# Decoding moved from the feed-forward into the attention heads, scaling of the exponentials moved to ScalarE

### Which function is being tuned?

```python
# x [4,512,512], ctx_1024 [4,512,256]; 16 heads of 128; feed-forward of 4096
def attention(x):                       # Wq, Wk, Wv, Wo
    q, k = rope(heads(x @ Wq)), rope(heads(x @ Wk))
    s = where(causal, -1e30, q @ k.T / sqrt(128))
    return merge(softmax(s) @ heads(x @ Wv)) @ Wo

def cross(x):                           # query and key come from the context
    q, k = ctx_1024 @ xWq.T + bq, ctx_1024 @ xWk.T + bk
    return x @ softmax(q @ k.T).T       # mixes the 512 features of a token

def dequant(packed, scales):            # int32 words, two 4-bit codes in the low byte
    idx = stack([packed & 15, packed >> 4 & 15], -1).reshape(N, -1)
    return (LUT[idx].reshape(N, K // 32, 32) * scales[:, :, None]).reshape(N, K)

def ffn(x):
    gate, up = x @ dequant(gate).T, x @ dequant(up).T
    return (gelu_tanh(gate) * up) @ dequant(down).T

x = x + attention(layernorm(x)); x = x + cross(layernorm(x)); x = x + ffn(layernorm(x))
```

### What does the change do?

All 16 chunks of codes are decoded in heads 1 to 14: in a head, the three operations of separate stand before the masking and the two of combine after it; in heads 11 and 12 a second chunk is decoded at the end of the head. The results of all chunks are kept. The codes come to the device as bytes instead of int32 words, so ScalarE packs nothing. The multiplication of the exponentials by their inverse sums goes from VectorE to ScalarE, behind the exponentials. The first chunk's scaled weights are made in heads 13, 14 and 15 instead of 10, 11 and 12. Scales of gate and up are laid out so that one row of 256 serves four parts, and those of down are loaded once. The features of the last norm are permuted by the transposes instead of by the norm's own operation.

```diff
+BLOCKS = D // BLK
...
+RING = 4
+LAST_DECODED = 12
...
+DECODED = {s: (s - 1,) for s in range(1, 11)}
+DECODED.update({11: (10, 11), 12: (12, 13), 13: (14,), 14: (15,)})
...
-        codes = place("codes", [P, 3 * D], I32)
-        packed = place("packed", [P, 2, 3 * D], U8)
-        bits = place("bits", [P, 3, 3 * D // 4], I32)
-        value = place("value", [P, 2, 2, 3 * D], FP8)
-        scales = [place("scales0", [P, 3 * D], F32), None]
+        value_at = cursor[0]
+        value = place("value", [P, NF, 3, 2, D], FP8)
+        value_end = cursor[0]
+        packed = place("packed", [P, RING, 3 * D], U8)
+        bits = place("bits", [P, 3, D // 4], I32)
+        scales_gu, scales_dn = place("scales_gu", [P, 2, 2 * FW], F32), place("scales_dn", [P, D], F32)
         w_hi, w_lo = [None, None], [None, None]
-        early_at = cursor[0]
...
-        FIRST_WEIGHTS = (10, 11, 12)
+        FIRST_WEIGHTS = (13, 14, 15)
...
             def ffn_codes(d):
-                needs(sp, s_pack, d)
-                sp.dma_start(codes[:, :], codes_in[d]).then_inc(s_codes, 16)
-
-            def ffn_scales(d, part):
-
-                if d == 1:
-                    sp.wait_ge(s_wqk_lo, H)
+                needs(sp, s_dec, d - RING + 1)
+                sp.dma_start(packed[:, d % RING, :], codes_in[0, d]).then_inc(s_codes[d % RING], 16)
+
+            def ffn_scales(d):
+
                 if d >= 2:
-                    sp.wait_ge(s_wf, nth_unit(d - 2, part + 1))
-                cols = (slice(0, 2 * D), slice(2 * D, 3 * D))[part]
-                src = scales_in[d, :, cols].unsqueeze(1).broadcast_to([SCALE_ROWS, WORDS_PER_SCALE, cols.stop - cols.start])
-                sp.dma_start(scales[d % 2][:, cols], src).then_inc(s_scales[part][d % 2], 16)
+                    sp.wait_ge(s_wf, nth_unit(d - 2, 1))
...
-                elif u == 9:
-                    ffn_codes(0)
-                    ffn_scales(0, 0)
-                    ffn_scales(0, 1)
-                if u in (13, 14, 16):
-                    ffn_codes((13, 14, 16).index(u) + 1)
-            for d in range(1, NF):
-                ffn_scales(d, 0)
-                if 3 < d + 1 < NF:
-                    ffn_codes(d + 1)
-                ffn_scales(d, 1)
+                for d in DECODED.get(u - 2, ()):
+                    ffn_codes(d)
+                if u == 14:
+                    ffn_scales(0)
+                    ffn_scales(1)
...
+                src = xn[:, n % 2, :].rearrange("q (c p) -> q c p" if n < TT + QT else "q (p c) -> q c p", c=KC)
                 for c in range(KC):
-                    last = pe.transpose(dst[:, c * P:(c + 1) * P], xn[:, n % 2, c * P:(c + 1) * P], ident[:, :])
+                    last = pe.transpose(dst[:, c * P:(c + 1) * P], src[:, c, :], ident[:, :])
...
+            def normalise(u):
+                for i, (_, cols) in enumerate(SCORES):
+                    act.wait_ge(s_inv, 2 * u + i + 1)
+                    act.activation(prob[:, cols], prob[:, cols], ACT.Copy, scale=sm_inv[:, i:i + 1]).then_inc(s_prob, 1)
...
-            def pack_codes(d):
-                act.wait_ge(s_codes, 16 * (d + 1))
-                needs(act, s_dec, d - 1)
-                low = codes[:, :].bitcast(U8).rearrange("p (n four) -> p n four", four=4)[:, :, 0]
-                copy(packed[:, d % 2, :], low, s_pack)
...
                 softmax(s)
+                normalise(s)
                 if s + 2 < H:
                     hi_of_query_key_weights(s + 2)
                 hi_of_output_weights(s + 2)
-                if s in (8, 11, 12):
-                    pack_codes((8, 11, 12).index(s))
                 if s in FIRST_WEIGHTS:
...
             softmax(H - 1)
+            normalise(H - 1)
+            hi_of_ffn(0, 2)
...
-                if f + 4 < NF:
-                    pack_codes(f + 4)
...
             def mask_and_maxima(u):
 
-                needs(dve, s_exp, 2 * u)
+                needs(dve, s_prob, 2 * u)
...
-            def normalise(u):
-                for i, (_, cols) in enumerate(SCORES):
+            def inverse_sums(u):
+                for i in range(2):
                     dve.wait_ge(s_exp, 2 * u + i + 1)
                     dve.reciprocal(sm_inv[:, i:i + 1], sm_sum[:, i:i + 1]).then_inc(s_inv, 1)
-                    dve.wait_ge(s_inv, 2 * u + i + 1)
-                    dve.tensor_scalar(prob[:, cols], prob[:, cols], sm_inv[:, i:i + 1], None, ALU.mult).then_inc(s_prob, 1)
...
+            def coded(d):
+                word = packed[:, d % RING, :].bitcast(I32).rearrange("p (w c) -> p w c", w=3)
+                return word, *(value[:, d, :, nib, :].bitcast(I32) for nib in range(2))
+
             def separate(d):
-                word = packed[:, d % 2, :].bitcast(I32)
-                dve.wait_ge(s_pack, d + 1)
+                word, low, high = coded(d)
+                dve.wait_ge(s_codes[d % RING], 16 * (d // RING + 1))
                 needs(dve, s_dec, d)
-                dve.tensor_scalar(bits[:, 0, :], word, NIBBLE_SIGN, 4, ALU.bitwise_and, ALU.logical_shift_left)
-                dve.tensor_scalar(bits[:, 1, :], word, NIBBLE_MAG, 2, ALU.bitwise_and, ALU.logical_shift_left)
-                dve.tensor_scalar(bits[:, 2, :], word, HIGH_MAG, 2, ALU.bitwise_and, ALU.logical_shift_right).then_inc(s_bits, 1)
+                dve.tensor_scalar(low, word, NIBBLE_SIGN, 4, ALU.bitwise_and, ALU.logical_shift_left)
+                dve.tensor_scalar(bits[:, :, :], word, NIBBLE_MAG, 2, ALU.bitwise_and, ALU.logical_shift_left)
+                dve.tensor_scalar(high, word, HIGH_MAG, 2, ALU.bitwise_and, ALU.logical_shift_right).then_inc(s_bits, 1)
 
             def combine(d):
-                word = packed[:, d % 2, :].bitcast(I32)
-                low, high = (value[:, d % 2, nib, :].bitcast(I32) for nib in range(2))
-                if d >= 2:
-                    dve.wait_ge(s_wf, nth_unit(d - 2, 2))
+                word, low, high = coded(d)
                 dve.wait_ge(s_bits, d + 1)
-                dve.tensor_tensor(low, bits[:, 0, :], bits[:, 1, :], ALU.bitwise_or)
-                dve.scalar_tensor_tensor(out=high, in0=word, scalar=HIGH_SIGN, in1=bits[:, 2, :],
+                dve.tensor_tensor(low, low, bits[:, :, :], ALU.bitwise_or)
+                dve.scalar_tensor_tensor(out=high, in0=word, scalar=HIGH_SIGN, in1=high,
                                          op0=ALU.bitwise_and, op1=ALU.bitwise_or).then_inc(s_dec, 1)
...
             def weights(chunk, w):
-                cols = slice(w * D, (w + 1) * D)
+                src, dst = value[:, chunk, w, :, :], w_f[:, w, :, :]
                 dve.wait_ge(s_dec, chunk + 1)
-                dve.wait_ge(s_scales[w // 2][chunk % 2], 16 * (chunk // 2 + 1))
+                if w < 2:
+                    dve.wait_ge(s_scales_gu[chunk % 2], 16 * (chunk // 2 + 1))
+                    src, dst = (a.rearrange("p n (i c) -> p (n i) c", i=2) for a in (src, dst))
+                    factor = scales_gu[:, chunk % 2, w * FW:(w + 1) * FW].unsqueeze(1).broadcast_to([P, 4, FW])
+                else:
+                    dve.wait_ge(s_scales_dn, 16)
+                    factor = scales_dn[:, :].unsqueeze(1).broadcast_to([P, 2, D])
                 if chunk > 0:
                     dve.wait_ge(s_fw_lo, nth_unit(chunk - 1, w))
                 else:
                     dve.wait_ge(s_wv_lo, KC * NG)
-                    dve.wait_ge(s_v, TT * (NG - 1))
-                if chunk == 1:
                     dve.wait_ge(s_v, TT * NG)
-                dve.scalar_tensor_tensor(out=w_f[:, w, :, :], in0=value[:, chunk % 2, :, cols], scalar=FP4_AS_FP8,
-                                         in1=scales[chunk % 2][:, cols].unsqueeze(1).broadcast_to([P, 2, D]),
+                dve.scalar_tensor_tensor(out=dst, in0=src, scalar=FP4_AS_FP8, in1=factor,
                                          op0=ALU.mult, op1=ALU.mult).then_inc(s_wf, 1)
...
                     lo_of_context(s - 1)
+                for d in DECODED.get(s, ())[:1]:
+                    separate(d)
                 mask_and_maxima(s)
+                for d in DECODED.get(s, ())[:1]:
+                    combine(d)
                 if s in FIRST_WEIGHTS:
                     weights(0, FIRST_WEIGHTS.index(s))
-                normalise(s)
+                inverse_sums(s)
...
-                if s in (9, 11, 12):
-                    separate((9, 11, 12).index(s))
-                    combine((9, 11, 12).index(s))
+                for d in DECODED.get(s, ())[1:]:
+                    separate(d)
+                    combine(d)
...
-                if f + 3 < NF:
-                    separate(f + 3)
...
-                    combine(f + 3)
```

More of the change, by code:

```diff
@@ L40 @@
 BLK = 32
-WORDS_PER_SCALE = BLK // 2
-SCALE_ROWS = P // WORDS_PER_SCALE
+BLOCKS = D // BLK
+ROWS_PER_BLOCK = P // BLOCKS
+SCRATCH = 1024
+RING = 4
+LAST_DECODED = 12
 EPS = 1e-5
-SCRATCH = 1024
 NEG = -1e30
@@ L82, with decoder_layer @@
 UNITS += [(NF - 1, 2)]
```

(99 more changed lines are left out.)

1 line of the change is left out of this document (removed).

### What does the profiler show before the change?

How to read it: one execution, slowest core, us unless ns; L and a number is a source line. 1 busy time by engine, 2 the same in 40 slices (tenths; PEclk the granted TensorE clock), 3 DMA queues, 4 the chain that set the end, 5 groups by cost and what they waited for, 6 DMA issues and landing times.

```text
span 395.2 us, 5955 instructions; the slowest of 8 cores (392.2 to 395.2 us)
## 1 busy us (share of the span) xinstructions
PE 357.1 (90%) x2114; PEld 307.5 (78%) x2114; DVE 324.1 (82%) x657; ACT 200.7 (51%) x329; POOL 84.6 (21%) x55
## 2 busy tenths in 40 slices
PE   7699799999999999999999989899888888888896
PEld 4278687887888877887777779798888877777785
DVE  0977767786876768898777889999999999999962
ACT  1566245544655753576445526655555555555430
POOL 0226441344444323664331000000000000000000
PEclk9989979999999999999999999899999999999999
DMA  6971721533271225231331006555556556552001
GB/s 195 271 210 46 214 74 43 106 108 107 79 212 41 70 82 159 80 119 41 109 140 49 0 2 166 165 163 153 158 157 155 159 158 154 154 157 79 24 2 53
DMA packets 15757, 45.60 MB, mean 115 GB/s; under 512 B 1648, under 2 KB 2416, under 8 KB 15728
## 3 DMA queue, kind: packets, MB, share of 16 engines
q1 hardware_dynamic: 15728, 45.23, 39.8%
HBM read 44.70 MB, written 0.52 MB: 114 GB/s over the span
## 4 chain that ended last, share of the span: by engine, by line
PE 44%; DVE 32%; issue 16%; DMA 3%; ACT 2%; SPq 2%; DVEq 0%
PE bank L383 12%; PE bank L385 11%; PE bank L384 11%; DVE w_lo L952 6%; DVE w_f L945 6%; DMA wqk_raw<-wqk_in 3%; DVE g_lo L1072 2%; DVE gated L1065 2%; DVE value L931 2%; PE bank L441 2%; DVE value L930 2%; PE bank L481 1%; PE bank L462 1%; PE bank L465 1%; PE bank L463 1%
## 5 line engine op out<-in xcount | busy, mean ns | idle before, releaser
L383 PE MATMUL bank<-xT,w_hi 128*128 128x256 f32 x252 | 70.6, 280 | 0.0
L385 PE MATMUL bank<-xT,w_lo 128*128 128x256 f32 x252 | 70.4, 279 | 0.0
L384 PE MATMUL bank<-xT,w_hi 128*128 128x256 f32 x252 | 70.3, 279 | 0.0
L642 ACT ACTIVATE w_hi<-w_f 128x1024 fp32r<-128x1024 f32 x48 | 50.5, 1055 | 33.3 <-DVE w_f L945 32.4
L347 POOL TENSOR_TENSOR wh_lo<-wqk_raw,wh_hi 128x1024 fp32r<-128x1024 f32 x16 | 39.2, 2448 | 102.7 <-ACT wh_hi L642 102.7
L945 DVE SCALAR_TENSOR_TENSOR w_f<-value,scales 128x1024 f32<-128x1024 fp8e4 x48 | 57.5, 1223 | 2.4
L952 DVE TENSOR_TENSOR w_lo<-w_f,w_hi 128x1024 fp32r<-128x1024 f32 x45 | 53.7, 1219 | 0.3 <-ACT w_hi L642 0.3
L383 PEld LDWEIGHTS bank<-xT,w_hi 128*128 128x128 f32 x252 | 47.3, 188 | 0.6
L384 PEld LDWEIGHTS bank<-xT,w_hi 128*128 128x128 f32 x252 | 47.2, 187 | 0.6
L385 PEld LDWEIGHTS bank<-xT,w_lo 128*128 128x128 f32 x252 | 47.4, 188 | 0.0
L383 PE MATMUL bank<-xT,wh_hi 128*128 128x256 f32 (+1 forms) x128 | 44.1, 344 | 0.2 <-DVE xT L854 0.2
(11 more groups left out here) (120 smaller groups left out, 813.5 us busy)
## 6 DMA issues: line engine op xcount, KB each, us to landing
codes<-codes_in SPq DMA_DIRECT2D x16, 768.0 KB, 7.7
wqk_raw<-wqk_in SPq DMA_DIRECT2D x16, 512.0 KB, 3.7
scales<-scales_in SPq DMA_DIRECT2D x16, 512.0 KB
wv_raw<-wv_in SPq DMA_DIRECT2D x16, 256.0 KB, 6.3
wo_raw<-wo_in SPq DMA_DIRECT2D x16, 256.0 KB, 3.9
scales<-scales_in SPq DMA_DIRECT2D x16, 256.0 KB
cx<-ctx_in SPq DMA_DIRECT2D x2, 256.0 KB, 3.4
x<-x_in SPq DMA_DIRECT2D x2, 256.0 KB, 6.0
```

Source lines behind the costliest of these rows:

```text
L383: pe.matmul(dst, hi, rhi, start=first, stop=False)
L384: pe.matmul(dst, hi, rlo, start=False, stop=False)
L385: return pe.matmul(dst, lo, rhi, start=False, stop=last)
L642: act.activation(dst, src, ACT.Copy).then_inc(done, 1)
```

### How long did it take before?

| what | value |
|---|---|
| median of 3 runs | 399.56 us (398.19 to 399.65) |
| the profiled execution's own time | 397.05 us |
| its span | 395.2 us (slowest core) |
| TensorE busy | 357.1 us, 90% |
| VectorE busy | 324.1 us, 82% |
| ScalarE busy | 200.7 us, 51% |
| GpSimd busy | 84.6 us, 21% |
| DMA | 45.60 MB, mean 115 GB/s |
| idle of TensorE ahead of the first product of down, until the low part of the gated values | 16.9 us |

### What was expected?

The prediction took TensorE to limit the heads and VectorE the feed-forward. From 399.56 us it took 18.5 for the feed-forward, then added 1 for the heads and 1.5 for the last head: about 383.5 us, range 378 to 390.

### Faster or slower?

The edit saved 4.1% of the run time.

The changed kernel took 383.34 and 382.34 us, and the ratio to the kernel before is 0.9593 (95% interval 0.9553 to 0.9633): 399.56 × 0.9593 = 383.3 us. Two more of its executions, of 396.66 and 397.77 us, in which one die had its clock lowered, and one such of the kernel before, of 412.56 us, are left out of all that follows. The profiled execution took 383.34 us, with a span of 381.5 us on its slowest core.

A forecast was written before the change was run, and what follows sets the result against it.

The forecast's parts named there:

- TensorE as the next limit: Feed-forward: with 1.76 us of decoding gone, VectorE needs about 8.25 us a chunk, below TensorE's 8.57, so TensorE limits.
- TensorE's need at 8.57 us a chunk: Feed-forward: TensorE alone would need about 8.57 us a chunk, from 34.30 us busy for four chunks.
- the gain at 18.5 us: Feed-forward: 1.4 to 1.45 us come off each of the 13 chunks that decoded, about 18.5 us.
- the smaller DMA traffic is worth nothing: Whole kernel: fewer DMA bytes gain nothing, as the DMA share is 0.55 in the feed-forward and nothing waits.
- the heads 0 to 2 us for decoding: Heads: about 1.76 us of decoding in each of 14, mostly hidden behind TensorE's work; 0 to 2 us lost.
- the last head 1.5 us: Last head: a weight product before its reciprocals and a ScalarE rounding after them, with nothing to hide behind, cost 1.5 us.
- a relief of 0.84 us a head to VectorE: Heads: normalising, 0.42 us twice a head, leaves VectorE for ScalarE, so VectorE gains only a net 0.9 us a head.
- The way to 404 us: Heads: longer path from scores to probabilities stops TensorE 1.4 us or more each, losing 22 us; slower outcome's chance 0.03.

### Why was the prediction right in its sign and time, and where its terms missed?

The main cause: in the feed-forward VectorE was the limit, at 10.0 us a chunk, and 13 chunks each carried five decoding operations on it. With those operations alone left out of the kernel before, and packing, int32 codes and all transfers kept, the feed-forward went from 149.3 to 128.7 us on the cores whose clock stayed up and the time from 399.1 to 379.2 us. With them put back into the changed kernel it went from 128.7 to 154.6 us and the time to 404.3 us; 5.1 us of that are a slower layout of what two of the operations write.

- The prediction had TensorE as the next limit, after 1.76 us a chunk came off VectorE. That was right: TensorE was busy 40.00 of 40 us, and its wait for the low part of the gated values fell from 16.9 to 1.0 us.
- It sized TensorE's need at 8.57 us a chunk, from 34.30 us of busy time for four chunks, and so the gain at 18.5 us. The gain was under-sized. A full TensorE does 285 matmuls in 40 us, which is 8.42 us a chunk, and 13 × (10.0 - 8.42) = 20.5 us; 20.6 were measured. The busy time of a TensorE that still waits is too long a measure: the first product of down, behind the wait, lasted 425 ns on average before and 396 after, which is 0.11 of the 0.15 us a chunk.
- It said that the smaller DMA traffic is worth nothing, as nothing waits. In the feed-forward this held: with ScalarE packing and a DMA share of 0.65 the chunks ran at the same 285 matmuls in 40 us. It left out that the first decoding, now in head 1, waits for its codes: 0.6 us on two cores and 2.3 to 3.6 us on six, the two slowest among them. The mean of heads 0 and 1 grew by 0.8 us only, as before the change the clock fell there on four cores.
- It charged the heads 0 to 2 us for decoding, mostly hidden. Heads 0 to 14 took 176.7 us instead of 174.9. That is inside, but not where it was looked for: heads 2 to 12, with 13 of the 16 decodings, gained 1.0 us, mostly from head 9, where a decoding at the end of the head had gone. Two heads lost. For TensorE head 13 grew by 1.1 us: the combining of a chunk (about 1 us) and a weight product (1.22 us) both stand ahead of the inverse sums, ScalarE waits 1.33 us for them and has three roundings to do before the copy of the turned probabilities, and TensorE waits 1.82 us for that copy. Either one alone does no such harm: without the decoding the head took 10.2 us, with the weight product behind the inverse sums 10.0, as before the change. Head 14 grew by 0.95 us: the last chunk is separated ahead of its masking, and one of these operations took 1.07 us instead of 0.35 beside a GpSimd subtraction. Without the decoding this head too took 10.0 us. The prediction had priced the weight product in the last head alone, and no meeting with GpSimd.
- It charged the last head 1.5 us. This was under-sized: the stretch from there to the feed-forward grew by 2.1 us on five cores and by 3.7 on three. Two waits of TensorE make most of the first number, 1.3 us for the scaled exponentials and 0.5 us for the copy behind ScalarE's rounding; with the scaling back on VectorE the stretch was 0.9 us shorter. The difference on the three cores is the clock, below.
- It counted the scaling's move as a relief of 0.84 us a head to VectorE. That was the wrong reason. With the scaling put back on VectorE, heads 2 to 12 kept their time to 0.1 us, yet the kernel took 386.3 us. The move pays in heads 13 and 14: behind a combining and a weight product, VectorE's scaling meets GpSimd and is blocked, 2.29 us instead of 0.35, and TensorE's clock falls for 3.4 us in each of the two heads. How much each of the two costs was not separated.
- The misses nearly cancel, so a forecast only 0.2 us from the 383.3 us measured is luck: 20.6 gained against 18.5 expected, 1.8 and 2.7 lost against 1 and 1.5, in all 15.4 us of the mean span (394.0 to 378.6) with a last 0.7 us. That 0.7 us lies before the first masking, where the means of the six kernels differ by as much (36.6 to 37.6 us).
- The way to 404 us that the prediction named, the longer path from scores to probabilities stopping TensorE by 1.4 us in every head, did not happen. Such a stop grew in three heads only, by about 1 us each in heads 13 and 14 and by 1.7 us in the last one.

### What carries over to other kernels?

Read from the stage which engine bounds it, subtract the work that leaves, and take the next engine's need from a stretch in which it is full, not from its busy time while it waits. Work moved into the shadow of a busy TensorE is nearly free in the repeated middle if it stands in a gap of its own engine: around the masking a decoding cost heads 2 to 10 nothing, but head 11, with a second one at its end, took 12.4 us, where it took 11.2 us with only one, around the masking. Such work is paid for at the ends: look at the first and the last two or three iterations one by one, and at all the cores, as the first data may come late on most of them. Two delays may each be harmless and together not. Before a piece of work is put ahead of a short VectorE operation, look at what GpSimd does at the later time.

### What did the runs show of the hardware?

In these traces a VectorE `tensor_scalar` from SBUF to SBUF waited for a GpSimd subtraction that had started first, if it wrote one run without gaps. The scaling of 256 columns took 2.29 us instead of 0.35 and ended at 196.16 us, 0.16 us after GpSimd's work that began at 193.56 and took 2.44; the norm's subtraction took 1.69 us instead of 0.49. Operations that read PSUM do not: the product with the sine table (512 columns) took 0.69 us in all 16 heads of the kernel before, each time with GpSimd at work. Nor does a `tensor_scalar` that writes in three pieces: in head 14 after the change, under one GpSimd subtraction, separating the last chunk took its usual 0.54 us for the operation that writes three pieces, and right behind it 1.07 us instead of 0.35 for the one that writes a single run. The Trainium skill, in "SBUF — State Buffer", section "Who interferes with whom", says that the pair of SBUF ports which VectorE and GpSimd share is an exclusive lock, that two-port modes which `tensor_scalar` can enter need it, and that the second to issue blocks until the first ends. By that rule, the traces agree, for the scaling and the norm alike.

The same operation on the same 384 words took 0.35 us when it wrote one run of 384 words and 0.54 us when it wrote three runs of 128 with gaps between them: 5.1 us over 13 chunks in the run with the decoding put back.

A short idle time of TensorE can cost more than itself. The last stretch took 25.85 us on core 0 and 27.45 on core 1, with the same waits of TensorE in both. Stretches of core 1 and then of core 0, after the change:

```profile
220.00:240.00 20.00, 18.60 (x107) 16.01 (x105) 13.62 (x49) 6.87 (x13) 2.35 (x1) 0.91 0.00 1
```

```profile
220.00:240.00 20.00, 17.99 (x115) 15.53 (x114) 17.40 (x52) 6.19 (x10) 0.00 (x0) 1.00 0.04 12
```

On cores 1, 3 and 5 the clock fell from 2.4 to 1.2 GHz for some 3.5 us (0.91 over 20 us, at half speed), from about the end of TensorE's waits of 1.3 and 0.5 us on, and 1.6 us were lost; on the five others it did not. In the kernel before no core's clock fell in this stretch, nor with the decoding put back, where the two waits were the same. Cores 1 and 5, the two slowest, had both this fall and a long wait for the first codes. What decides between cores with the same waits was not tried.
